# Two-layer cross-attention network on one core: the first attention in 64-column matmul tiles, its last key chunk merged, its row-sum product moved

## What was changed

For the first attention alone, every matmul in its blocks is issued in tiles of 64 output columns: a look and a score matmul of 128 become two halves, written to PSUM partitions 0 to 63 and 64 to 127. The keys end at 1597, padded with zeros to 1600. The last chunk (61 keys) of both heads goes into one bank, the one head in the lower and the other in the upper half, so that it takes one exponential of 512 columns; its sum is added in two small steps on GpSimd. The "spread" moves from before look 2 to before look 8. TensorE's loop over the first three blocks of a pair is written out. The turn takes its maxima as a broadcast of one column to 64. The second attention keeps its form.

```diff
 KCH = -(-CTX // P)
+KEYS0 = ORG + -ORG % 64
 HEADS = 16
...
     own_sum = hp == 2
+    keys = ORG if own_sum else CTX
+    narrow = 64 if own_sum else P
+    merged = KCH - 1 if own_sum else None
     rounds = hp // 2
...
     QUARTERS = 4
-    PIECE = -(-CTX // QUARTERS)
-    PIECES = [0, PIECE, 2 * PIECE, CTX - PIECE]
+    PIECE = -(-keys // QUARTERS)
+    PIECES = [0, PIECE, 2 * PIECE, keys - PIECE]
     PER_HEAD = TPB * QUARTERS
...
-    TAIL_AT = {2: "spread"} if own_sum else {4: "sums", 12: "spread"}
+    TAIL_AT = {8: "spread"} if own_sum else {4: "sums", 12: "spread"}
     INVERT_AT = 3
     ADDERS = 2
-    ADDS = [len(range(a, KCH, ADDERS)) - 1 for a in range(ADDERS)]
+    ADDS = [len(range(a, KCH, ADDERS)) - 1 + (a == (KCH - 1) % ADDERS) for a in range(ADDERS)]
+    SCORES = 2 * NS - (merged is not None)
...
-        return max(1, c // ADDERS)
+        return ADDS[c % ADDERS] if c == merged else max(1, c // ADDERS)
...
-            c = a + ADDERS * (k + 1)
-            rows = rows_of(c, ORG)
+            c = min(a + ADDERS * (k + 1), KCH - 1)
             engine.wait_ge(probs_ready, n * NS + c + 2)
...
                 engine.wait_ge(sums_added[a], n * ADDS[a] + ADDS[a] + k)
-                first = sums[a][0:rows]
-            ops.tensor_tensor(sums[a][0:rows], first[0:rows] if k == 0 else first, probs[0:rows, c % ring],
-                              ALU.add).then_inc(sums_added[a], 1)
+                first = sums[a]
+            if c == merged:
+                j = k - (ADDS[a] - 2)
+                rows = slice(64 * j, 64 * j + rows_of(c, ORG))
+                ops.tensor_tensor(sums[a][rows, j, :], sums[a][rows, j, :], probs[rows, c % ring, 0, :], ALU.add).then_inc(sums_added[a], 1)
+            else:
+                ops.tensor_tensor(sums[a][:], first if k == 0 else first[:], probs[:, c % ring], ALU.add).then_inc(sums_added[a], 1)
...
                     at = PIECES[quarter]
-                    nc.tensor.matmul(ps[:, bank, 0:PIECE], qst[0:p1_rows, par, j, 0, bass.ds(b * BLK + t * P, P)],
-                                     kst[0:p1_rows, par, j, 0, at:at + PIECE], start=True, stop=True).then_inc(look_ready, 1)
+                    for m0 in range(0, P, narrow):
+                        query = bass.ds(b * BLK + t * P, P) if narrow == P else slice(b * BLK + t * P + m0, b * BLK + t * P + m0 + narrow)
+                        ins = nc.tensor.matmul(ps[m0:m0 + narrow, bank, 0:PIECE], qst[0:p1_rows, par, j, 0, query],
+                                               kst[0:p1_rows, par, j, 0, at:at + PIECE], start=True, stop=True)
+                    ins.then_inc(look_ready, 1)
                 elif kind == "sums":
...
                     for t in range(TPB):
-                        ins = nc.tensor.matmul(ps[0:shift + 1, bank, t * P:(t + 1) * P],
-                                               shifts[:, i * TPB + t, :], mem.identb[:], start=True, stop=True)
+                        if own_sum:
+                            ins = nc.tensor.matmul(ps[shift:P, bank, t * P:(t + 1) * P],
+                                                   shifts[:, i * TPB + t, :].to_broadcast([P, P - shift]), mem.identb[:], start=True, stop=True)
+                        else:
+                            ins = nc.tensor.matmul(ps[0:shift + 1, bank, t * P:(t + 1) * P],
+                                                   shifts[:, i * TPB + t, :], mem.identb[:], start=True, stop=True)
                     ins.then_inc(turned, 1)
...
                     pe.wait_ge(probs_ready, n * NS + (1 if st or NS % 2 else 0))
+                if c == merged:
+                    if q:
+                        return
+                    for w, (stack, rows) in enumerate(passes):
+                        for j in range(2):
+                            ins = nc.tensor.matmul(ps[64 * j:64 * j + 64, S_BANKS + 2 * (st % 2), :],
+                                                   kst[0:rows, par, j, stack, c * P:c * P + 64],
+                                                   qst[0:rows, par, j, stack, bass.ds(b * BLK, BLK)],
+                                                   start=(w == 0), stop=(w == stacks - 1))
+                    ins.then_inc(scores_ready, 1)
+                    return
                 for w, (stack, rows) in enumerate(passes):
-                    ins = nc.tensor.matmul(ps[0:k, S_BANKS + 2 * (st % 2) + q, :], kst[0:rows, par, j, stack, c * P:c * P + k],
-                                           qst[0:rows, par, j, stack, bass.ds(b * BLK, BLK)],
-                                           start=(w == 0), stop=(w == stacks - 1))
+                    for m0 in range(0, k, narrow):
+                        m1 = min(m0 + narrow, k)
+                        ins = nc.tensor.matmul(ps[m0:m1, S_BANKS + 2 * (st % 2) + q, :], kst[0:rows, par, j, stack, c * P + m0:c * P + m1],
+                                               qst[0:rows, par, j, stack, bass.ds(b * BLK, BLK)],
+                                               start=(w == 0), stop=(w == stacks - 1))
                 ins.then_inc(scores_ready, 1)
...
             def values(c, par, n):
-                k = rows_of(c, CTX)
+                k = P if c == merged else rows_of(c, CTX)
                 pe.wait_ge(probs_ready, n * NS + (c + 1) * rounds + 1)
...
                     ins = nc.tensor.matmul(ps[width * j:width * (j + 1), O_BANK, :], vst[0:k, par, c, width * j:width * (j + 1)],
-                                           probs[0:k, slot, j % 2, :], start=(c == 0), stop=(c == KCH - 1))
+                                           probs[0:k, slot, 0 if c == merged else j % 2, :], start=(c == 0), stop=(c == KCH - 1))
                 ins.then_inc(values_done, 1)
...
                     g = i * 2 + par
-                    with pe.Fori(0, BLOCKS - 1) as b:
-                        whole_block(par, b, par, b + 1, g * BLOCKS + b)
+                    if narrow == P:
+                        with pe.Fori(0, BLOCKS - 1) as b:
+                            whole_block(par, b, par, b + 1, g * BLOCKS + b)
+                    else:
+                        for b in range(BLOCKS - 1):
+                            whole_block(par, b, par, b + 1, g * BLOCKS + b)
...
                     dve.wait_ge(look_reduced, m * UNITS + k + 1)
-                    nc.vector.tensor_reduce(shifts[:, j * TPB:(j + 1) * TPB, shift:shift + 1], peaks[:, j * TPB:(j + 1) * TPB],
+                    nc.vector.tensor_reduce(shifts[:, j * TPB:(j + 1) * TPB, 0 if own_sum else shift:1 if own_sum else shift + 1], peaks[:, j * TPB:(j + 1) * TPB],
                                             AX.X, ALU.max, negate=True).then_inc(shifts_ready, 1)
...
                 k = rows_of(st // rounds, CTX)
-                act.wait_ge(scores_ready, (n * NS + st + 1) * 2)
+                act.wait_ge(scores_ready, n * SCORES + min(2 * st + 2, SCORES))
...
                         act.wait_ge(sums_added[a], (n - back) * ADDS[a] + ADDS[a] + added(c))
-                nc.scalar.activation(probs[0:k, st % ring], ps[0:k, S_BANKS + 2 * (st % 2):S_BANKS + 2 * (st % 2) + 2, :],
-                                     ACT.Exp, scale=scale).then_inc(probs_ready, 1)
+                if st == merged:
+                    nc.scalar.activation(probs[:, st % ring, 0, :], ps[:, S_BANKS + 2 * (st % 2), :], ACT.Exp, scale=scale).then_inc(probs_ready, 1)
+                else:
+                    nc.scalar.activation(probs[0:k, st % ring], ps[0:k, S_BANKS + 2 * (st % 2):S_BANKS + 2 * (st % 2) + 2, :],
+                                         ACT.Exp, scale=scale).then_inc(probs_ready, 1)
...
-        def value_copies(vst, values, g, par):
+        def value_copies(vst, values, g, par, last_head=None):
             cols = bass.ds(g * P, P)
             n = CTX - (KCH - 1) * P
+            if last_head is not None:
+                n = ORG - (KCH - 1) * P
+                return [(vst[:, par, 0:KCH - 1, :], values[0:KCH - 1, :, cols].rearrange("c p n -> p c n"))] + [
+                    (vst[64 * j:64 * j + n, par, KCH - 1, last_head * j:last_head * (j + 1)],
+                     values[KCH - 1, 0:n, bass.ds(g * P + last_head * j, last_head)]) for j in range(2)]
             return [(vst[:, par, 0:KCH - 1, :], values[0:KCH - 1, :, cols].rearrange("c p n -> p c n")),
```

More of the change, by code:

```diff
@@ L118, in prologue @@
         tmp = sb("p_tmp", [P, 5, TILES])
-        ks = sb("ks", [P, 2, 2, CTX], BF16)
+        ks = sb("ks", [P, 2, 2, KEYS0], BF16)
         kc = sb("kc", [P, 3, CTX], BF16)
@@ L368, in _ @@
                 dve.wait_ge(proj_out, U_K + KPIECES * (p + 1))
-                nc.vector.tensor_copy(ks[:, p % 2, :, ORG:CTX], ks[:, p % 2, :, ORG - 1:ORG].to_broadcast([P, 2, IPA])).then_inc(k_padded, 1)
+                nc.vector.memset(ks[:, p % 2, :, ORG:KEYS0], 0.0).then_inc(k_padded, 1)
                 if p == 0:
@@ L744, in attention @@
         peaks = sb("peaks", [P, hp * TPB, QUARTERS])
-        shifts = sb("shifts", [P, hp * TPB, shift + 1], BF16)
```

(30 more changed lines are left out.)

## What the kernel has to compute

```python
x = x + _L0_xattn_ref(_layernorm(x), ctx_768, ...)     # 2048 x 256, context 1601 x 192
# inside:
k_in = org_ctx @ Wk + _lora(org_ctx, ...)              # the first 1597 rows
v_in = org_ctx @ Wv + _lora(org_ctx, ...)
s = jnp.einsum('bhid,bhjd->bhij', q, k) * SCALE        # 16 heads of 64
p = jax.nn.softmax(s, axis=-1)
o = jnp.einsum('bhij,bhjd->bhid', p, v)
```

## The kernel as it stood

| | before |
|---|---|
| median of 3 runs | 2680.59 us (2671.71 to 2680.98) |
| profiled execution | span 2675.2 us |
| PE busy | 2402.8 us (90%) |
| VectorE (DVE) busy | 2007.5 us (75%) |
| ScalarE (ACT) busy | 1158.8 us (43%) |
| GpSimd (POOL) busy | 627.4 us (23%) |
| mean granted TensorE clock | 0.949 |
| stretch 900 to 1100 us, inside the first attention | PE 191.08, DVE 176.72, ACT 91.51, POOL 84.84 us busy, clock 1.00 |

### Profiler output for the unedited kernel

How to read it: one execution, slowest core, us unless ns; L and a number is a source line. 1 busy time by engine, 2 the same in 40 slices (tenths; PEclk the granted TensorE clock), 3 DMA queues, 4 the chain that set the end, 5 groups by cost and what they waited for, 6 DMA issues and landing times. The chain is left out here.

```text
span 2675.2 us, 38778 instructions
## 1 busy us (share of the span) xinstructions
PE 2402.8 (90%) x11670; PEld 998.4 (37%) x11670; DVE 2007.5 (75%) x3309; ACT 1158.8 (43%) x1312; POOL 627.4 (23%) x296
## 2 busy tenths in 40 slices
PE   7998999999999999999989973999998999998906
PEld 4454333333333333333347651333333333345405
DVE  5635788888888888888854665888887888854593
ACT  1122444444444444444431210566665666622551
POOL 0001344444444444444421212000000000050240
PEclk9988999999999999999999995899999999998958
DMA  5423202020202020200010005303104000010000
GB/s 171 163 80 72 52 0 55 0 54 0 54 0 54 0 54 0 54 0 0 0 36 1 12 24 90 49 0 39 16 0 56 0 1 1 0 36 0 0 0 32
DMA packets 58237, 84.21 MB, mean 31 GB/s; under 512 B 7396, under 2 KB 41042, under 8 KB 58164
## 3 DMA queue, kind: packets, MB, share of 16 engines
q1 hardware_dynamic: 52778, 76.44, 12.1%
q10 hardware_dynamic: 5386, 6.78, 1.5%
HBM read 46.52 MB, written 24.10 MB: 26 GB/s over the span
## 5 line engine op out<-in xcount | busy, mean ns | idle before, releaser
L979 DVE TENSOR_REDUCE a_peaks<-ps 128x1 f32<-128x401 f32 x2144 | 1130.4, 569 | 236.4 <-PE ps L860 210.3
L1066 ACT ACTIVATE a_probs<-ps 128x1024 f32<-128x1024 f32 (+1 forms) x834 | 831.4, 1022 | 677.4 <-PE ps L886 657.7
L886 PE MATMUL ps<-a_qst,a_kst 128*128 (+5 forms) x2502 | 766.0, 381 | 10.7 <-ACT a_probs L1066 9.9
L860 PE MATMUL ps<-a_kst,a_qst 128*128 128x401 bf16 (+1 forms) x2144 | 687.4, 346 | 47.4 <-DMA a_kst<-keys 21.8
L899 PE MATMUL ps<-a_probs,a_vst 128*64 128x512 f32 (+2 forms) x3328 | 664.2, 611 | 0.0
L779 POOL TENSOR_TENSOR a_sums<-a_sums,a_probs 128x1024 f32<-128x1024 f32 (+1 forms) x160 | 389.6, 2435 | 410.7 <-ACT a_probs L1066 410.7
L860 PEld LDWEIGHTS ps<-a_kst,a_qst 128*128 (+3 forms) x2144 | 197.5, 98 | 708.0 <-DVE a_peaks L979 375.8
L886 PEld LDWEIGHTS ps<-a_qst,a_kst 128*128 128x128 bf16 (+3 forms) x2502 | 243.8, 99 | 208.0 <-issue 31.3
L899 PEld LDWEIGHTS ps<-a_probs,a_vst 128*64 128x64 f32 (+2 forms) x3328 | 117.9, 121 | 219.3 <-issue 208.6
L810 POOL TENSOR_TENSOR attn<-a_outs,a_spread_sums 128x512 f32 x16 | 20.2, 1264 | 681.1 <-ACT a_spread_sums L1076 681.1
L779 DVE TENSOR_TENSOR a_sums<-a_sums,a_probs 128x1024 f32<-128x1024 f32 x128 | 155.7, 1217 | 2.9 <-ACT a_probs L1066 0.9
(11 more groups left out here) (246 smaller groups left out, 1939.1 us busy)
## 6 DMA issues: line engine op xcount, KB each, us to landing
a_qst<-qs_attn SPq DMA_DIRECT2D x44, 256.0 KB
a_kst<-keys SPq DMA_DIRECT2D x48, 200.1 KB
a_vst<-values SPq DMA_DIRECT2D x12, 768.0 KB
keys<-ks SPq DMA_DIRECT2D x8, 800.5 KB, 3.7
values<-vs SPq DMA_DIRECT2D x12, 512.0 KB, 2.7
a_kst<-keys ACTq DMA_DIRECT2D x24, 200.1 KB, 5.6
a_qst<-queries SPq DMA_DIRECT2D x18, 256.0 KB
values<-vc SPq DMA_DIRECT2D x12, 256.0 KB, 2.0
```

What stands on the lines that cost most here:

```text
L860: nc.tensor.matmul(ps[:, bank, 0:PIECE], qst[0:p1_rows, par, j, 0, bass.ds(b * BLK + t * P, P)], kst[0:p1_rows, par, j, 0, at:at + PIECE], ...
L886: ins = nc.tensor.matmul(ps[0:k, S_BANKS + 2 * (st % 2) + q, :], kst[0:rows, par, j, stack, c * P:c * P + k], qst[0:rows, par, j, stack, b ...
L979: nc.vector.tensor_reduce(peaks[:, j * TPB + t, quarter:quarter + 1], ps[:, bank, 0:PIECE], AX.X, ALU.max).then_inc(look_reduced, 1)
L1066: nc.scalar.activation(probs[0:k, st % ring], ps[0:k, S_BANKS + 2 * (st % 2):S_BANKS + 2 * (st % 2) + 2, :], ACT.Exp, scale=scale).then_in ...
```

## On the chip

Faster: a run takes 2.3% less time than it did.

The changed kernel takes 2615.98 us (median of 4 runs, 2613.58 to 2616.07) against 2677.59 us (median of 4 runs) for the kernel before in the same series: a ratio of 0.9769, 95% interval 0.9753 to 0.9784, so 61.6 us less. The profiled execution has a span of 2614.2 us.

A forecast was written before the change was run, and what follows sets the result against it. TensorE streams almost without a gap, with VectorE close behind and limiting the gain; a block falls from 33.45 to 31.1 us, 32 x 2.35 = 75 us less, giving 2606 us, 8 times in 10 between 2575 and 2655.

The forecast's parts named there:

- A change between 128-column and 64-column matmuls: At each value product in the first attention: switching matmul width costs TensorE 0.24 to 0.26 us a step, which all tiles alike save.
- Halves could fail to hide their weight loads: Slower case: 80 more exposed loads a block of 0.10 us are 8 us, block grows 5.6 us, 2860 us; slower 0.11.
- A block takes 33.45 us: Length of one of the 32 first-attention blocks before the change, from (1374.1 - 337.1) / 31.
- The work outside VectorE's stretch without looks: Rest of a first-attention block, 33.45 - 8.6 = 24.8 us, said to hold some 9.4 steps where time is saved.
- VectorE's own work at 29.6 us a block: VectorE's busy time in a first-attention block, 29.6 us, taken as the floor under the block's length.
- 9.4 steps at 0.25 us: Key-chunk steps of a block outside VectorE's stretch without looks: 9.4 x 0.25 = 2.3 us less a block.
- VectorE's stretch between the reciprocal and the end of the join: VectorE takes no look for 8.6 us; the merged chunk and part of TensorE's saving fall there and buy nothing.
- The later row-sum product gives up its wait of 1.16 us: The later spread loses its 1.16 us wait, but the fourth look then waits for a bank: 0.1 us counted.
- The block of 31.1 us: Forecast length of a first-attention block after the change, 31.1 us, above VectorE's floor of 29.6.

## Review

### Why the prediction was right in its direction and 10 us too low

The change took 61.6 us off (2677.59 to 2615.98 us) where 75 were forecast (from a median of 2680.59 us for the kernel before), to 2606 us in a range of 2575 to 2655. The main cause is the tile width: the 64-column tiles alone, with the last chunk unmerged and the row-sum product (the "spread") in its old place, took the kernel from 2678.8 to 2597.1 us (-81.7). Merging the last chunk on top took it to 2585.3 (-11.8). Moving the row-sum product behind six more looks then cost 30.7 us, up to 2616.0. The three make -62.8 us; the last step crosses two series, whose kernels before differ by 1.2 us. The 64-column run has TensorE's loop written out as well; with 128-column tiles, the loop written out, the chunk merged and the product moved, the kernel was only 0.4% faster than before.

- *A change between 128-column and 64-column matmuls costs 0.24 to 0.26 us a step (one key chunk).* Right. A product with the values fell from 1.01 to 0.86 us and the look ahead of it from 0.26 to 0.17; with 128-column tiles put back alone both returned, and the kernel took 2666.9 us.
- *Halves could fail to hide their weight loads (2860 us).* They hide them: two halves of a look take 0.17 us from start to start, the same as one look of 128 columns streams.
- *A block takes 33.45 us.* Wrong by a slip of reading: the last of the 31 intervals is 10.5 us, and the other 30 are 34.22 us each. The work outside VectorE's stretch without looks was so put at 24.8 us where it was 25.6, and VectorE's own work at 29.6 us a block where the same share of 34.22 us gives 30.2. The saving was reckoned from the steps, so this moved the sum little.
- *9.4 steps at 0.25 us save 2.35 us a block.* Too large. The tiles alone saved 34.22 - 31.66 = 2.56 us a block: 0.53 of it in VectorE's stretch between the reciprocal and the end of the join of the sums, which leaves 2.03 us for the steps. Over 32 blocks the term was some 10 us too large.
- *VectorE's stretch between the reciprocal and the end of the join takes 8.6 us, so what TensorE saves there buys nothing.* It missed. The stretch was 8.58 us and shrank to 8.05 us with the tiles alone and to 7.66 with the merged chunk. VectorE's multiply ends 0.55 us after GpSimd's last add of exponentials, and a faster TensorE brings that add forward against the reciprocal (2.74 us behind its start in place of 3.28); two short adds let the multiply through between them. It paid 0.9 us a block.
- *The later row-sum product gives up its wait of 1.16 us and the fourth look waits in its place, which counts 0.1 us.* (The block of 31.1 us is 33.45 - 2.35, so the 0.1 does not show in the sum.) This is the step that failed furthest. VectorE takes no look in its stretch, so the wait only changed its place, to the fourth look, and grew from 1.16 to 1.93 us. Part of that is TensorE arriving sooner: with the product back in its old place the wait was 1.61 us. The rest is the move itself: the product could start when the join ended, 7.7 us after the start of the reciprocal, while the fourth look needs a PSUM bank that VectorE frees only by taking one more look, at 8.2 us. With the product back a block was 0.30 us shorter: 9 us over 30 blocks.
- *Not in the prediction at all: the clock.* After the wait of 1.93 us the granted clock stood at half (1.2 GHz) for 3.4 us in 14 of 30 blocks, each 1.67 us longer: 23 us. The waiting is the cause, not the tiles: with all 64-column tiles but VectorE taking three looks ahead of the join, the wait was 0.67 us (up to 1.5 in three blocks), the clock stayed up, and the kernel took 2568.9 us; the kernel before with VectorE delayed by 1.05 us, its tiles untouched, waited 2.07 us and fell to half clock in 17 of 30 blocks (2730.8 us in a single run against 2677.0).

9 and 23 us make 32, next to the 30.7 us measured for the move. That the forecast came near the mark is in part luck, because two misses nearly cancelled: VectorE's shorter stretch gave some 0.9 x 30 = 27 us that it left out, and the move took 31 us that it left out. With the 10 us by which the steps were put too high, 75 - 10 + 27 - 31 = 61 us, near the 61.6 measured.

### What to carry to other kernels

Where matmuls of 128 and 64 columns alternate on a TensorE that streams without gaps, splitting the wide ones in two halves makes all tiles alike. Here it cost nothing in streaming and took 82 us off 2679. A wait is not removed by putting off the instruction that shows it; find the engine that sets it, and see what meets it next (here a PSUM bank that VectorE had not freed). Once TensorE is faster, look at its longest single wait and at the clock behind it: shortening that wait by a new order on VectorE gave 47 us more than the change did (2568.9 against 2616.0 us). And when a block's length is taken from first and last start, check that the intervals are all alike.

### What the runs showed of the hardware that was not expected

A wait of about 2 us in an otherwise full TensorE stream can bring the clock down. In the blocks of the first attention:

| kernel | longest wait in most blocks | TensorE idle in a block | blocks of 30 with 3.4 us at half clock |
|---|---|---|---|
| the change, three looks taken ahead of the join | 0.67 us (three blocks 1.1 to 1.5) | 1.0 us (1.3 to 1.7) | 0 |
| before | 1.16 us | 1.5 us | 0 |
| 64-column tiles alone | 1.48 us | 1.9 us | 0 |
| the change with 128-column tiles | 1.53 us | 1.6 to 2.0 us | 0 |
| the change, row-sum product back in its old place | 1.61 us | 1.8 us | 0 |
| the change, last chunk unmerged | 1.79 us | 2.2 us | 16 |
| the change | 1.93 us | 2.1 us | 14 |
| before, with VectorE delayed by 1.05 us | 2.07 us | 2.5 to 2.7 us | 17 |

Each row comes from one profiled execution. The mean clock of the timed runs bears out two of them: 0.940 to 0.942 in the four runs of the change, and 0.946 to 0.948 in the four with the product back. Both columns part the kernels that fell from those that didn't, the longest wait and the whole idle time of a block, so these runs don't show which of the two it hangs on. Why some blocks of a run fall and others with the same wait don't was not tried.

The half-clock stretch doesn't start at once when the wait ends. After the wait that ended at 918.91 us three looks and the scores between them ran at full pace (0.17 to 0.20 us a look, 0.43 us for the scores behind it), and the product of 920.32 us is the first slow one.
